# The fourth sequence's logits ahead of the first expert block, and its dispatch ahead of the first result

## The chip, the cores and the metric

The kernel runs on one core of a Trainium2 chip. The metric is the device time of one execution in microseconds (us), the median of three runs of the same program. The matmul engine is called TensorE (PE in the profile), the others VectorE (DVE), ScalarE (ACT), GpSimd (POOL) and SyncE (SP).

## What is computed

Four sequences of 512 tokens with 128 features each, all in float32. First a mixing layer, then a layer of eight experts of which each token uses two; both with a normalisation ahead of them and one behind.

```python
x = x + _layernorm(_L0_attn_ref(_layernorm(x), ...))      # mixing along the sequence, decayed, causal
x = x + _layernorm(_L0_ffn_ref(_layernorm(x), ...))

def _L0_ffn_ref(x, router_w, w1, w2):
    logits = xt @ router_w
    probs = softmax(logits)
    top_p, top_i = top_k(probs, 2)
    for e in range(8):
        gate_e = sum(where(top_i == e, top_p, 0.0))
        hidden = gelu(xt @ w1[e], approximate=True)
        out = out + gate_e[:, None] * (hidden @ w2[e])
```

## The kernel before

The 2048 tokens lie in 16 tiles of 128. The mixing layer is done sequence by sequence with matmuls against a Toeplitz matrix of decay powers. For each sequence the kernel then normalises the tokens (`normalise`, ScalarE), turns the four tiles (`turn_tokens`, TensorE), copies them out of the matmul's memory (`n3t_copy`, ScalarE), multiplies them with the router (`logits`), finds the two best experts on VectorE (`route`), and ranks the tokens within each expert on TensorE (`ranks`). VectorE ends `route` with the row that each of the 2 x 512 tokens takes in a table in device memory (`slots`), which has a region for each expert. GpSimd writes the rows there with eight indirect DMAs for a sequence (`dispatch`, L384 to L393), one for each of four tiles and two choices. A pair of tile and choice is called a lot.

The experts work on blocks of 128 rows of one expert's region. There are 39 blocks. For each block SyncE loads the rows (`load_block`, L276 to L282, after a register load of the row's address), TensorE turns them (`turn_rows`), ScalarE copies them (`rows_out`), VectorE copies the expert's first weights (`fetch`), TensorE multiplies (`up`), ScalarE applies gelu (`gelu`), TensorE multiplies with the second weights (`down`), VectorE multiplies with the gate (`gated`), and GpSimd writes the result row by row to another table (`send`, L419 to L426), once more an indirect DMA. A step i on TensorE (`step`, L668 to L673) turns block i+2, does `up` of block i+1 and `down` of block i.

The buffers of a block's rows (`xg`) and results (`y`) are rings of eight. A row of `xg` holds the address to which `send` writes, so `load_block(1, j)`, the load of block 8+j, waits until the send of block j has landed (semaphore `y_sent[j]`). Blocks 0 to 7 are taken from the first two sequences alone, blocks 8 to 15 from the first three, and the rest when all four are dispatched. Three tables (`batch_table`, VectorE) say which block has which expert and rows.

The order on each engine is written out by hand, and each engine's instructions run in that order:

- SyncE: the loads of blocks 0 to 7, then `load_block(1, 0)`, `load_block(1, 1)`, then `pad(0)` and `pad(1)`, then `pad(j)` and `load_block(1, j)` in turn for j from 2 to 7 (L290 to L304), then the loads of block 16 and on, which also wait for all pads to land. A pad is a DMA that fills the rest of an expert's region.
- GpSimd: `dispatch(0)`, `dispatch(1)`, `dispatch(2)`, then three sends, then two lots of sequence 3 ahead of each of sends 3 to 6, then the remaining sends (L415 to L438).
- TensorE: the router work of sequences 0 to 2, then 12 products without use (`warm_up`), the turns of blocks 0 and 1, `turn_tokens(3)`, `up` of block 0, `logits(3)`, and then the steps, with `ranks(3)` ahead of step RANKED_AFTER (L677 to L688).
- VectorE (L1035 to L1040): `fetch` of blocks 0 and 1, eight steps of the second table, `fetch(2, 2)`, which waits until `up` of block 0 has ended, and then `route(3)` in turn with the second table and the work of the first RANKED_AFTER blocks:

```python
fetch(0, 0)
fetch(1, 1)
some(second_table, 8)
fetch(2, 2)
run(route(3), blocks(range(RANKED_AFTER), 6), second_table)
run(blocks(range(RANKED_AFTER, RING), 2), batch_table(2))
```

- ScalarE (L532 to L544): `normalise(3, 2)`, the copies of blocks 0 and 1, `n3t_copy(3)`, a gelu without use that brings gelu's function table, the gelu of block 0, `rows_copy(3)`, then copies and gelus of the blocks, with the exponentials of `route(3)` (`exps(3)`, another function table) ahead of the turn RANKED_AFTER.

Of the kernel before, what the change touches and what calls it, by code (L numbers as in the profile page):

```python
# [27 lines left out]
EPS = 1e-5  # L28
WARMING = 14
WARMING_AGAIN = 12  # L30
RANKED_AFTER = 2
SENT_FIRST = 3
LOTS_PER_SEND = 2
LOWEST = -3e38
PIECES = ((0, 2), (2, 4), (4, 8), (8, 12), (12, 14), (14, 16))
ROOT_GUESS = 0x5f3759df
# [4 lines left out]
RING = 8  # L41
# [5 lines left out]
ROUNDS = BLOCKS // RING  # L47
# [13 lines left out]
def build(nc, x_in, keys_in, scalars_in, router_in, w1_in, w2_in, out, slots, returned):  # L61
    ctx = ExitStack()
    with ctx:
# [181 lines left out]
        def of_seq(s):  # L245
            return slice(CHUNKS * s, CHUNKS * (s + 1))

        def tiles_of(s):
            return range(CHUNKS * s, CHUNKS * (s + 1))
# [7 lines left out]
        def wait_normed(engine, first, done, s, tiles=CHUNKS):  # L257

            if s == 0:
                engine.wait_ge(first, tiles)  # L260
            else:
                engine.wait_ge(done, CHUNKS * (s - 1) + tiles)
# [65 lines left out]
        def _(pool):  # L328
# [55 lines left out]
            def dispatch(s, lots):  # L384

                pool.wait_ge(slots_done, s + 1)
                pool.wait_ge(gates_done, K * (s + 1))
                pool.wait_ge(rows_copied, s + 1)
                for c, k in lots:
                    t = CHUNKS * s + c  # L390
                    pool.indirect_dma_start(  # L391
                        out=slots, out_offset=bass.IndirectOffsetOnAxis(ap=slot_of[:, t, k:k + 1], axis=0),
                        in_=rows[:, t, k, :], in_offset=None).then_inc(dispatched[max(s - 1, 0)], 16)  # L393

            lots = [(c, k) for c in range(CHUNKS) for k in range(K)]
# [19 lines left out]
            dispatch(0, lots)  # L415
            dispatch(1, lots)
            dispatch(2, lots)

            def send(i, j):  # L419

                pool.wait_ge(y_done, i + 1 + PAIR)
                pool.sem_inc(sends, 1)
                pool.indirect_dma_start(  # L423
                    out=returned,
                    out_offset=bass.IndirectOffsetOnAxis(ap=xg[j][:, ADDR:ADDR + 1].bitcast(I32), axis=0),
                    in_=y[j][:], in_offset=None).then_inc(y_sent[j], 16)  # L426


            for j in range(SENT_FIRST):
                send(j, j)  # L430
            for j in range(SENT_FIRST, RING):
                dispatch(3, lots[LOTS_PER_SEND * (j - SENT_FIRST):LOTS_PER_SEND * (j - SENT_FIRST + 1)])
                send(j, j)
            with pool.Fori(1, ROUNDS) as r:
                for j in range(RING):
                    send(r * RING + j, j)
            for j in range(REST):
# [20 lines left out]
        def _(act):  # L458
# [9 lines left out]
            def normalise(s, n, dst, src, done, tiles=range(CHUNKS)):  # L468

                if (s, n) in ROOTS:  # L470
                    act.wait_ge(late_shift_done, s - 1)
                else:
                    act.wait_ge(shift_done[n], s)
                for t in tiles_of(s)[tiles.start:tiles.stop]:
                    act.activation(dst[:, t, :], src[:, t, :], ACT.Identity, bias=shift[n][:, t:t + 1],
                                   scale=rstd[n][:, t:t + 1]).then_inc(done, 1)
# [5 lines left out]
            def n3t_copy(s):  # L482
                act.wait_ge(n3t_mm, CHUNKS * (s + 1))
                act.activation(n3_t[:, s, :], n3t_ps[s % 2][:], ACT.Copy).then_inc(n3t_out, 1)  # L484

            def rows_copy(s):
                wait_normed(act, n3_first, n3_done, s)
                act.activation(rows[:, of_seq(s), 1, 0:D], n3[:, of_seq(s), :], ACT.Copy).then_inc(rows_copied, 1)

            def exps(s):  # L490
                act.wait_ge(ldif_done, 2 * (s + 1))
                act.activation(ex[:], ldif[:], ACT.Exp).then_inc(exp_done, 1)
# [27 lines left out]
            def rows_out(i, k):  # L520

                act.wait_ge(xgt_mm, i + 1)
                act.wait_ge(up_mm, i + 1)
                act.activation(xg_t[k % 2][:], xgt_ps[k % 2][:, 0:P], ACT.Copy).then_inc(xgt_out, 1)  # L524

            def gelu(i, k):
                act.wait_ge(up_mm, i + 1 + PAIR)
                act.wait_ge(down_mm, i + 1)
                act.activation(hid_t[k % 2][:].rearrange("p c t -> p (c t)"), up_ps[k % 2][:],  # L529
                               ACT.Gelu_apprx_tanh).then_inc(gelu_done, 1)  # L530

            normalise(3, 2, n3, x1, n3_done)  # L532
            rows_out(0, 0)
            rows_out(1, 1)
            n3t_copy(3)

            act.activation(warm[:], scalars[:, 0:1], ACT.Gelu_apprx_tanh)
            gelu(0, 0)
            rows_copy(3)
            for j in range(RING):  # L540
                if j == RANKED_AFTER:
                    exps(3)
# [20 lines left out]
        def _(pe):  # L563
# [6 lines left out]
            def warm_up(products):  # L570
                for _ in range(products):
                    pe.matmul(bank[5][:, 0:P], hankel[:, 0, :], hankel[:, 1, :], start=True, stop=True)  # L572
# [23 lines left out]
            def turn_tokens(s):  # L596
                for c in range(CHUNKS):
                    wait_normed(pe, n3_first, n3_done, s, c + 1)
                    pe.transpose(n3t_ps[s % 2][:, P * c:P * (c + 1)], n3[:, CHUNKS * s + c, :], ident[:]) \
                        .then_inc(n3t_mm, 1)  # L600

            def logits(s):
                if s:
                    pe.wait_ge(logits_out, s)
                pe.wait_ge(n3t_out, s + 1)
                for c in range(CHUNKS):
                    mm = pe.matmul(logit_ps[:, c, :], n3_t[:, s, P * c:P * (c + 1)], router[:],  # L607
                                   start=True, stop=True)
                mm.then_inc(logits_mm, 1)

            def ranks(s):

                pe.wait_ge(picks_done, s + 1)
                pe.matmul(rank_ps, below[:], picks[:, s, :, :], start=True, stop=False)  # L614
                for c in range(CHUNKS - 1):
                    pe.matmul(rank_ps[:, c + 1:, :], ones[:],
                              picks[:, s, c:c + 1, :].broadcast_to([P, CHUNKS - 1 - c, E]),
                              start=False, stop=c == CHUNKS - 2)
                for c in range(CHUNKS):
                    mm = pe.matmul(total_ps, ones[:], picks[:, s, c, :], start=c == 0, stop=c == CHUNKS - 1)  # L620
                mm.then_inc(rank_mm, 1)
# [18 lines left out]
            def turn_rows(i, r, j, k):  # L640

                pe.wait_ge(xg_loaded[j], r * 16 + 16)
                pe.wait_ge(xgt_out, i + 1)
                pe.transpose(xgt_ps[k % 2][:, 0:P], xg[j][:, 0:D], ident[:]).then_inc(xgt_mm, 1)  # L644

            def up(i, k):

                pe.wait_ge(w1_ready, i + 1 + PAIR)
                pe.wait_ge(xgt_out, i + 1 + PAIR)
                pe.wait_ge(gelu_done, i + 1)  # L650
                for c in range(FC):
                    mm = pe.matmul(up_ps[k % 2][:, P * c:P * (c + 1)], w1_now[k % 2][:, P * c:P * (c + 1)],  # L652
                                   xg_t[k % 2][:], start=True, stop=True)
                mm.then_inc(up_mm, 1)
# [19 lines left out]

            warm_up(WARMING_AGAIN)  # L677
            pe.wait_ge(table_done[0], 2)
            pe.wait_ge(w2_loaded, 16)
            turn_rows(0, 0, 0, 0)  # L680
            turn_rows(1, 0, 1, 1)
            turn_tokens(3)
            up(0, 0)
            logits(3)
            for j in range(RING):
                if j == RANKED_AFTER:
                    ranks(3)
# [15 lines left out]
        def _(dve):  # L703
# [202 lines left out]
            def run(*parts):  # L906

                parts = list(parts)
                while parts:
                    parts = [p for p in parts if next(p, "ended") != "ended"]  # L910
# [88 lines left out]
            def fetch(i, k):  # L999

                e = dve.value_load(block_expert[0:1, bass.ds(i, 1)], min_val=0, max_val=E - 1)
                dve.wait_ge(up_mm, i + 1)
                dve.tensor_copy(w1_now[k % 2][:], w1[:, bass.ds(e, 1), :].rearrange("p a f -> p (a f)")) \  # L1003
                    .then_inc(w1_ready, 1)
# [33 lines left out]
# [4 lines that stand above are left out]
# [60 lines left out]
```

## Time and profile before

| | |
|---|---|
| three runs | 180.04, 181.11, 181.34 us, median 181.11 us |
| profiled execution, first to last instruction (span) | 179.8 us |
| its own time | not given apart from the span; the shortest run is 0.24 us above the span |
| TensorE, VectorE, ScalarE, GpSimd busy | 66%, 54%, 35%, 55% of the span |
| mean granted TensorE clock | 0.815 of full speed |

All times in the rows below are microseconds from the start of the span. In a timeline a row is: start, duration, engine, line, operation, output and inputs, count, and in brackets how long the engine sat idle before it and what released it. A float32 product of 128 x 128 x 128 is recorded as two matmuls, so the eight matmuls of an `up` (L652) or a `down` (L663) are four products.

### The profile page before, as it was taken

How to read it: one execution, taken by the hardware profiler on the slowest of the kernel's cores; microseconds unless marked ns; L12 is line 12 of the kernel's file. 1: busy time of each engine (PE TensorE's matmuls, PEld its weight loads, DVE VectorE, ACT ScalarE, POOL GpSimd, SP SyncE). 2: the span in 40 equal slices, each digit the busy share in tenths (PEclk: the TensorE clock that was granted, in tenths of full speed). 3: DMA queues.
4: the chain of work that ended last, by engine and by line, in shares of the span. 5: the costliest groups of instructions: out<-in, count | busy, mean ns of one | idle time of the engine just before them, and what ended most of it. 6: DMA issues, size and time to landing. Idle time of an engine off the chain costs nothing.

```text
span 179.8 us, 3780 instructions
## 1 busy us (share of the span) xinstructions
PE 118.6 (66%) x861; PEld 109.5 (61%) x862; DVE 96.5 (54%) x459; ACT 63.7 (35%) x142; POOL 99.3 (55%) x151
## 2 busy tenths in 40 slices
PE   0696993164419199979994899999999998000000
PEld 0684772142319099979884899999999998000000
DVE  1694697989998404667443043443444343045950
ACT  3018612234200362744341144543544442003540
POOL 6358623567777770257777444654554645333850
PEclk9999999555555855999999699999999999655555
DMA  3600029971111252003423223222223201185061
GB/s 68 196 0 2 2 78 346 380 265 48 59 44 59 76 117 52 25 34 108 119 78 104 94 54 89 59 60 76 71 59 80 70 29 44 35 271 190 2 199 34
DMA packets 19022, 16.97 MB, mean 94 GB/s; under 512 B 2512, under 2 KB 15824, under 8 KB 19008
## 3 DMA queue, kind: packets, MB, share of 16 engines
q1 hardware_dynamic: 14368, 7.80, 16.8%
q0 software_dynamic: 2272, 4.69, 7.2%
q10 hardware_dynamic: 2368, 4.33, 6.9%
q8 instruction: 5, 0.08, 0.2%
q14 instruction: 9, 0.07, 0.1%
HBM read 10.07 MB, written 6.73 MB: 93 GB/s over the span
## 4 chain that ended last, share of the span: by engine, by line
PE 37%; DVE 20%; POOL 15%; DMA 12%; issue 9%; ACT 2%; SPq 1%; DVEq 0%; ACTq 0%; POOLq 0%
PE bank L652 16%; PE bank L663 14%; POOL slots_dram L391 6%; DMA yk<-returned_dram 4%; DMA returned_dram<-y,xg 3%; DMA xg<-slots_dram 3%; POOL rstd L377 2%; PE bank L644 2%; DVE normed L812 2%; PE bank L607 2%; POOL rstd L449 2%; DMA scalars<-scalars_dram 2%; DVE toep L732 2%; POOL returned_dram L423 1%; DVE st L763 1%
## 5 line engine op out<-in xcount | busy, mean ns | idle before, releaser
L423 POOL DMA_INDIRECT returned_dram<-y,xg x39 | 39.2, 1006 | 37.5 <-DVE y L1011 34.3
L652 PE MATMUL bank<-xg_t,w_now 128*128 128x128 f32 x312 | 45.1, 291 | 1.1 <-DVE w_now L1003 1.0
L663 PE MATMUL bank<-w,hid_t 128*128 x312 | 42.6, 282 | 0.0
L652 PEld LDWEIGHTS bank<-xg_t,w_now 128*128 128x128 f32 x312 | 40.8, 204 | 2.6 <-DVE w_now L1003 1.8
L663 PEld LDWEIGHTS bank<-w,hid_t 128*128 128x128 f32 x312 | 39.5, 198 | 0.1
L391 POOL DMA_INDIRECT slots_dram<-rows,slot_of x32 | 31.3, 979 | 10.3 <-issue 9.1
L529 ACT ACTIVATE hid_t<-bank 128x512 f32<-128x512 f32 x39 | 23.3, 597 | 28.0 <-PE bank L652 28.0
L1003 DVE COPY w_now<-w 128x512 f32 x39 | 17.0, 436 | 26.7 <-issue 14.5
L1011 DVE TENSOR_SCALAR y<-bank,xg 128x128 f32<-128x128 f32 x39 | 13.7, 350 | 26.1 <-PE bank L663 25.7
L524 ACT ACTIVATE xg_t<-bank 128x128 f32<-128x128 f32 x39 | 10.8, 277 | 23.1 <-PE bank L644 23.1
L644 PE MATMUL bank<-ident,xg 128*128 128x128 f32 x39 | 11.7, 300 | 7.7 <-DMA xg<-slots_dram 7.6
L558 ACT ACTIVATE mixed<-n,shift,rstd 128x128 f32<-128x128 f32 x14 | 5.9, 484 | 16.6 <-POOL shift L453 16.6
L644 PEld LDWEIGHTS bank<-ident,xg 128*128 128x128 f32 x39 | 6.0, 154 | 8.7 <-DMA xg<-slots_dram 4.8
L572 PE MATMUL bank<-hankel 128*128 128x128 f32 x52 | 10.6, 398 | 0.0
L572 PEld LDWEIGHTS bank<-hankel 128*128 128x128 f32 x52 | 10.5, 311 | 0.0
L614 PE MATMUL bank<-picks,below 128*128 128x32 bf16 x4 | 0.8, 200 | 13.9 <-DVE picks L879 13.9
L377 POOL TENSOR_TENSOR rstd<-ve,minus_half 128x4 f32<-128x4 f32 x9 | 9.2, 1023 | 0.8
L372 POOL TENSOR_SCALAR ve<-mv 128x4 f32<-128x4 f32 x9 | 2.0, 222 | 13.4 <-DVE mv L717 13.1
L583 PE MATMUL bank<-decay_m,n 128*128 128x512 f32 (+3 forms) x32 | 9.2, 434 | 0.0
L614 PEld LDWEIGHTS bank<-picks,below 128*128 128x128 bf16 x4 | 0.4, 103 | 14.1 <-DVE picks L879 14.1
L607 PEld LDWEIGHTS bank<-router,n_t 128*128 128x128 f32 x32 | 6.4, 295 | 3.0 <-issue 2.1
L607 PE MATMUL bank<-router,n_t 128*128 128x8 f32 x32 | 6.5, 331 | 2.2 <-ACT n_t L484 2.2
(126 smaller groups left out, 151.8 us busy)
## 6 DMA issues: line engine op xcount, KB each, us to landing
xg<-slots_dram SPq DMA_DIRECT2D x39, 65.0 KB, 2.0
w<-w_dram ACTq DMA_DIRECT2D x1, 2048.0 KB, 9.8
x<-x_dram SPq DMA_DIRECT2D x4, 256.0 KB, 5.6
yk<-returned_dram SPq DMA_DIRECT2D x4, 256.0 KB, 5.4
yk<-returned_dram SPq DMA_DIRECT2D x2, 512.0 KB, 7.1
returned_dram<-y,xg POOLq DMA_INDIRECT x39, 2.7
slots_dram<-pads SPq DMA_DIRECT2D x8, 65.0 KB
slots_dram<-rows,slot_of POOLq DMA_INDIRECT x32, 2.3
```

The lines of the kernel that those rows point to most:

```text
L377: pool.tensor_tensor(out=rstd[n][:, t], in0=ve[n][:, t], in1=minus_half[:], op=ALU.pow) \
L391: pool.indirect_dma_start(out=slots, out_offset=bass.IndirectOffsetOnAxis(ap=slot_of[:, t, k:k + 1], axis=0), in_=rows[:, t, k, :], in_off ...
L423: pool.indirect_dma_start(out=returned, out_offset=bass.IndirectOffsetOnAxis(ap=xg[j][:, ADDR:ADDR + 1].bitcast(I32), axis=0), in_=y[j][:] ...
L524: act.activation(xg_t[k % 2][:], xgt_ps[k % 2][:, 0:P], ACT.Copy).then_inc(xgt_out, 1)
L529: act.activation(hid_t[k % 2][:].rearrange("p c t -> p (c t)"), up_ps[k % 2][:], ACT.Gelu_apprx_tanh).then_inc(gelu_done, 1)
L572: pe.matmul(bank[5][:, 0:P], hankel[:, 0, :], hankel[:, 1, :], start=True, stop=True)
L607: mm = pe.matmul(logit_ps[:, c, :], n3_t[:, s, P * c:P * (c + 1)], router[:], start=True, stop=True)
L644: pe.transpose(xgt_ps[k % 2][:, 0:P], xg[j][:, 0:D], ident[:]).then_inc(xgt_mm, 1)
L652: mm = pe.matmul(up_ps[k % 2][:, P * c:P * (c + 1)], w1_now[k % 2][:, P * c:P * (c + 1)], xg_t[k % 2][:], start=True, stop=True)
L663: mm = pe.matmul(y_ps[k % 2][:, 0:D], hid_t[k % 2][:, c, :], w2[:, bass.ds(e, 1), c, :].rearrange("p a f -> p (a f)"), start=c == 0, stop= ...
L1003: dve.tensor_copy(w1_now[k % 2][:], w1[:, bass.ds(e, 1), :].rearrange("p a f -> p (a f)")) \
L1011: dve.tensor_scalar(y[j][:], y_ps[j % 2][:, 0:D], xg[j][:, GATE:GATE + 1], None, ALU.mult) \
```

## The change

Nothing is computed in another way; the order on three engines is another one. TensorE does `turn_tokens(3)` and `logits(3)` ahead of the 12 products without use, and so ahead of the turns of blocks 0 and 1; `ranks(3)` comes ahead of step 1 where it came ahead of step 2. ScalarE does `n3t_copy(3)` and `rows_copy(3)` ahead of the copies of blocks 0 and 1, and `exps(3)` one turn earlier. GpSimd does all eight lots of `dispatch(3)` right behind `dispatch(2)`, ahead of the first send; the sends of blocks 0 to 7 move into the loop. VectorE's text is the same, but for RANKED_AFTER: `route(3)` runs in turn with the result of block 0 alone. SyncE's text is the same.

```diff
-RANKED_AFTER = 2
-SENT_FIRST = 3
-LOTS_PER_SEND = 2
+RANKED_AFTER = 1
...
             dispatch(0, lots)
             dispatch(1, lots)
             dispatch(2, lots)
+            dispatch(3, lots)
...
-            for j in range(SENT_FIRST):
-                send(j, j)
-            for j in range(SENT_FIRST, RING):
-                dispatch(3, lots[LOTS_PER_SEND * (j - SENT_FIRST):LOTS_PER_SEND * (j - SENT_FIRST + 1)])
-                send(j, j)
-            with pool.Fori(1, ROUNDS) as r:
+            with pool.Fori(0, ROUNDS) as r:
                 for j in range(RING):
                     send(r * RING + j, j)
...
             normalise(3, 2, n3, x1, n3_done)
+            n3t_copy(3)
+            rows_copy(3)
             rows_out(0, 0)
             rows_out(1, 1)
-            n3t_copy(3)
 
             act.activation(warm[:], scalars[:, 0:1], ACT.Gelu_apprx_tanh)
             gelu(0, 0)
-            rows_copy(3)
...
+            turn_tokens(3)
+            logits(3)
             warm_up(WARMING_AGAIN)
             pe.wait_ge(table_done[0], 2)
             pe.wait_ge(w2_loaded, 16)
             turn_rows(0, 0, 0, 0)
             turn_rows(1, 0, 1, 1)
-            turn_tokens(3)
             up(0, 0)
-            logits(3)
```

## Rows read from the trace of the kernel before

**Rows 1.** The page's first line: span of the profiled execution.

```profile
span 179.8 us, 3780 instructions
```

**Rows 2.** Timeline of TensorE, 95 to 107 us: turns of blocks 13 to 16.

```profile
95.26 0.33 PE L644 MATMUL bank<-ident,xg 128*128 128x128 f32 x1 [1.25 <-DMA xg<-slots_dram]
...
99.70 0.47 PE L644 MATMUL bank<-ident,xg 128*128 128x128 f32 x1 [2.22 <-DMA xg<-slots_dram]
...
103.19 0.27 PE L644 MATMUL bank<-ident,xg 128*128 128x128 f32 x1
...
105.09 0.27 PE L644 MATMUL bank<-ident,xg 128*128 128x128 f32 x1
```

**Rows 3.** Chain that ended last, around 97 us: start, us, what.

```profile
94.35 2.70 DMA returned_dram<-y,xg
97.21 2.44 DMA xg<-slots_dram
```

**Rows 4.** Timeline of GpSimd: last lot of sequence 2, first send, first lot of sequence 3.

```profile
66.76 0.98 POOL L391 DMA_INDIRECT slots_dram<-rows,slot_of  x1 [0.30 <-issue]
72.77 0.96 POOL L423 DMA_INDIRECT returned_dram<-y,xg  x1 [5.02 <-DVE y L1011]
...
80.19 0.96 POOL L391 DMA_INDIRECT slots_dram<-rows,slot_of  x1 [0.30 <-DVE y L1011]
```

**Rows 5.** Timeline of SyncE's queue, 58 to 110 us.

```profile
59.95 20.36 SPq L282 DMA_DIRECT2D xg<-slots_dram  x10
...
84.89 0.36 SPq L282 DMA_DIRECT2D xg<-slots_dram  x1
...
87.17 0.36 SPq L282 DMA_DIRECT2D xg<-slots_dram  x1
...
99.46 10.16 SPq L282 DMA_DIRECT2D xg<-slots_dram  x7
```

**Rows 6.** Timeline of ScalarE: normalisations of sequences 2 and 3, a table load, the exponentials.

```profile
43.73 0.86 ACT L475 ACTIVATE rows<-x,shift,rstd 128x128 f32<-128x128 f32 x2
...
58.34 1.65 ACT L475 ACTIVATE rows<-x,shift,rstd 128x128 f32<-128x128 f32 x4 [6.70 <-DVE shift L801]
...
73.58 1.28 ACT L492 ACT_TABLE_LOAD   x1
74.88 0.23 ACT L492 ACTIVATE ex<-ldif 128x36 f32<-128x36 f32 x1
```

**Rows 7.** Timeline of TensorE: logits of sequence 2, the products without use.

```profile
45.90 1.85 PE L607 MATMUL bank<-router,n_t 128*128 128x8 f32 x8 [0.78 <-ACT n_t L484]
...
53.39 5.38 PE L572 MATMUL bank<-hankel 128*128 128x128 f32 x24
```

**Rows 8.** Timeline of VectorE: end of `route(2)`, `fetch(2, 2)`, `route(3)`.

```profile
52.91 0.18 DVE L879 TENSOR_TENSOR picks<-pick 128x32 bf16<-128x32 f32 x1
...
54.48 0.17 DVE L903 CAST slot_of<-slotf 128x8 int32<-128x8 f32 x1
...
66.49 0.43 DVE L1003 COPY w_now<-w 128x512 f32 x1 [4.37 <-PE bank L652]
67.89 0.19 DVE L843 COPY lg<-bank 128x32 f32<-128x32 f32 x1 [0.97 <-PE bank L607]
...
69.63 0.18 DVE L872 SCALAR_TENSOR_TENSOR rest<-pick,lg 128x32 f32<-128x32 f32 x1
71.61 0.35 DVE L1011 TENSOR_SCALAR y<-bank,xg 128x128 f32<-128x128 f32 x1 [1.79 <-PE bank L663]
...
73.17 0.19 DVE L879 TENSOR_TENSOR picks<-pick 128x32 bf16<-128x32 f32 x1
...
76.33 0.17 DVE L903 CAST slot_of<-slotf 128x8 int32<-128x8 f32 x1
```

**Rows 9.** Stretches: length, busy time by engine, granted clock, DMA share, GB/s.

```profile
95.00:96.00 1.00, 0.74 (x6) 0.72 (x7) 0.54 (x1) 0.28 (x1) 0.69 (x2) 1.00 0.37 124
...
99.50:100.00 0.50, 0.30 (x2) 0.30 (x2) 0.00 (x0) 0.00 (x0) 0.50 (x1) 0.51 0.33 131
```

## The prediction

> **What bounds the kernel now.** I read the page first, for the span of 179.8 us [rows 1], then the chain of work that ended last, then the timelines of the engines from 44 to 110 us, where the change lies. The views are to be read from the end backwards. From step 13 on, TensorE is the bound: step 13 begins at 103.19 and step 14 at 105.09, 1.90 us later, and no wait stands ahead of either turn [rows 2]. The chain keeps this pace to the last block. So the change is worth what it moves the beginning of step 13, and nothing else in its stretch counts.
>
> What sets that beginning? Ahead of step 12, TensorE sat idle for 2.22 us, for the load of block 14 [rows 2]. The chain goes from there to that load, issued at 97.21, and to send 6, begun at 94.35, whose landing released it [rows 3]. From the beginning of a send to the load's issue it is 2.86 us, and from there to the turn at 99.70 it is 2.49 [rows 2, 3]. Send 6 was late because of GpSimd's queue: it was idle for 5.02 us until the first send at 72.77, although the last lot of sequence 2 had begun at 66.76; lots of sequence 3 came from 80.19 [rows 4], between the sends, one operation each 1.26 us (0.96 and 0.30 idle). Step 12 then ran at the lower clock and took 3.49 us.
>
> A second chain lies close behind: SyncE's queue. Its tenth load, block 9, ended at 59.95 + 20.36 = 80.31. Three pads come then, and the load of block 10 ended at 84.89 + 0.36 = 85.25, 4.94 us later. Each further pair of pad and load takes 2.28 (84.89 to 87.17) where nothing waits, and block 15 was loaded at 99.46 [rows 5].
>
> **The change, part by part.**
>
> TensorE, up to the first block. The normalisation of sequence 2 ended at 43.73 + 0.86 = 44.59 [rows 6] and its logits at 45.90 + 1.85 = 47.75 [rows 7], 3.16 later. That of sequence 3 ends at 58.34 + 1.65 = 59.99 [rows 6], so `logits(3)` ends near 63.15; before, VectorE could copy the result from 67.89 on [rows 8]. But the 12 products now stand behind it. They took 5.38 us [rows 7], 0.22 for each of 24 matmuls, against 0.11 of a full-clock step (1.90 for 17 or so). TensorE has hardly worked in the 5 us ahead of them in both kernels, so I take 5.38 again, less 0.2 for the overlap with the logits: turn 0 is at 68.3. If all ran at the full clock it would be 65.6; that is the lower end. The loads of blocks 0 and 1 were issued from 59.95 on [rows 5] and take 2.44 [rows 3], so nothing else holds the turn.
>
> VectorE. It can't use the early logits. `fetch(2, 2)` stands ahead of `route(3)` in its queue and waits for `up` of block 0: it sat idle for 4.37 us on that before [rows 8], and will again. Turn and copy take some 0.6, `up` 0.9 (half of a step without its turn), the fetch begins about 0.15 later and holds VectorE for 0.43: the logits are copied at 70.4, where it was 67.89 [rows 8]. From that copy to the end of L872 it is 69.81 - 67.89 = 1.92, in turn with the table's steps as before, so 72.3. Then comes the result of block 0. ScalarE ends its two copies at 69.2, loads gelu's table (1.28 for a load [rows 6]), and ends the gelu at 71.2; `down` ends at 72.2. So the result begins at 72.4. From it to `picks` it is 73.17 - 71.61 = 1.56, so 74.0; from `picks` over the ranks to the end of `slot_of` it is 54.65 - 52.91 = 1.74 in sequence 2, where the exponentials were there in time [rows 8]. The slots are known at 75.7, against 76.50 before [rows 8]. Moving the logits ahead by 4.7 us buys 0.8 there. `ranks(3)`, now ahead of step 1, waits for `picks` from 72.2 to 74.2; step 1 is queued behind it. That costs nothing at the end as long as steps 1 to 5 are through before block 8 comes: 5 x 1.90 from 74.6, and some 2 for the late `fetch(3)`, are done near 86, and even at 3.49 a step near 92.
>
> The exponentials. ScalarE ends the gelu of block 1 near 72.3, loads the table and has them at 73.9, ahead of the ranks. The load ended at 73.58 + 1.28 = 74.86 and the exponentials began at 74.88, 0.02 later [rows 6].
> The Trainium skill, "ScalarE: Activation LUTs", What ACT_TABLE_LOAD costs, gives a change of table an estimated 2.66 us, a drain of 1.38 included; by it the exponentials would end near 75.3 and the forecast would be some 1.0 us longer. The trace's 0.02 shows no such drain here, so I go by the row.
>
> GpSimd. It begins 0.8 after its release (the result ended at 71.96 [rows 8], the send began at 72.77 [rows 4]): the first lot is at 76.5, 3.7 ahead of the 80.19 of before. But all eight now stand ahead of send 0. 8 x 1.26 = 10.1, so send 0 begins at 86.6, where it began at 72.77, and send 1 at 87.85. By the queue alone send 6 comes at 86.6 + 6 x 1.26 = 94.2, as it did at 94.35 [rows 3], so the later sends are not what ends last any more. That sends 0 to 7 now stand in the loop I count as nothing: at most the register's step for each, which lies within the 0.30 between two operations.
>
> SyncE. The load of block 8 waits for send 0: 86.6 + 2.86 = 89.45, turned at 91.95. The load of block 9 follows send 1, at 90.7. Queued behind it are all eight pads and the loads of blocks 10 to 15, which before were under way from 81 on. 90.7 + 4.94 + 5 x 2.28 = 107.05 for the load of block 15, and step 13 begins 2.49 later, at 109.55. TensorE is there by then: step 6 from 91.95 at the lower clock (3.49), possibly step 7 too, then 1.90 each, end between 106.9 and 108.5. The loads from block 16 on wait for the last pad, issued near 105.9; landing like a load (2.44), with 0.5 to the next issue and 2.49 to the turn, that is 111.3, even with step 14 at 111.45.
>
> The sum: 109.55 - 103.19 = 6.36, so **+6.4 us**. The span goes from 179.8 to 186.2. The page gives no time around the span; the shortest of the three runs, 180.04, is 0.24 above it and the median 1.3. I put the difference on the median: 181.1 + 6.4 = **187.5 us**. Its bounds: turn 0 at 65.6 takes 2.7 off (+3.7); a first block at the lower clock adds 1.8 for its `up` and `down`, and exponentials that come late 0.5 (+8.7). The likeliest case's own range is 184.8 to 189.8.
>
> **The rivals.**
>
> First, not slower: the early logits do reach GpSimd early. This needs `route(3)` to run under the 12 products, and decides if the slots are known by about 68: 63.15 and the pieces of the route without its waits, 1.92 + 1.2 + 1.74, are 68.0. Then the lots begin at 68.8, in the idle time of 5.02 [rows 4], send 0 at 78.9, block 9 is loaded at 83.0 and block 15 at 99.35, as before, but TensorE no longer runs a step at the lower clock ahead of step 13, which begins at 101.85: -1.3, 179.8 us. Against it speaks the row of `fetch(2, 2)` with its 4.37 us.
>
> Second, milder: the pads go faster than 1.14 apiece when nothing interrupts them, and TensorE is the bound from step 6 on: 91.95 + 3.49 + 6 x 1.90 = 106.84, +3.7, 184.8 us. Against it: the pair took 2.28 with nothing waited for [rows 5].
>
> Third, worse: the repeated waits for loads put TensorE at the lower clock for all of steps 6 to 12: 91.95 + 7 x 3.49 = 116.4, +13.2, 194.3 us. Against it: after a wait of 1.25 us the clock stayed at 1.00, and only after the 2.22 it was 0.51 [rows 2, 9]; here the waits are 2.28 - 1.90 = 0.4.
> [...]
>
> **Chances.** The forecast 0.72, the first rival 0.13 (half of it faster by over 1%), the second 0.09, the third 0.06. About 1% is what a measurement of this kernel can tell from no change, as its three runs lie 0.7% apart. Faster by over 1% has 0.06, within 1% 0.08 (the other half and a little of the second rival), slower 0.86. The range is 183.0 to 190.5: it holds the forecast with its bounds and the second rival, and leaves out the first and the third.
>
> **What would show it.** In the changed profile turn 0 stands near 68.3, `fetch(2, 2)` near 70.0 and still ahead of the logits' copy, the end of `slot_of` near 75.7, eight lots without a send from 76.5, send 0 near 86.6, a wait of TensorE of 6 us or more ahead of step 6, then turns of blocks 10 to 15 some 2.28 apart, and step 13 near 109.5. I am wrong if the lots begin ahead of 70, if SyncE's pairs take under 2 us, or if TensorE begins step 13 within 2 us of 103.19.

## The result, and the profile after

The changed kernel takes 186.57 us in the median of four runs, the kernel before 180.6 in the same comparison: a ratio of 1.032, with a 95% interval of 1.024 to 1.040. It is slower. Two further comparisons on other chips, among the experiments below, gave 1.051 (1.039 to 1.062) and 1.050 (1.040 to 1.060). The ratios are not those of the medians given: executions of the kernel before spread from 176.6 to 181.6 us there, and those over 1.5% above the fastest are left out of a ratio. The profiled execution of the changed kernel has a span of 185.2 us and took 187.0, so 1.8 us lie around a span; the span of before was 179.8 [rows 1].

The timeline of VectorE after the change, from the fetch of block 2's weights to the end of `route(3)`. Line numbers are those of the changed kernel, some six lower than before.

```profile
69.91 0.43 DVE L997 COPY w_now<-w 128x512 f32 x1 [7.66 <-PE bank L646]
70.26 0.18 DVE L837 COPY lg<-bank 128x32 f32<-128x32 f32 x1
...
72.10 0.35 DVE L1005 TENSOR_SCALAR y<-bank,xg 128x128 f32<-128x128 f32 x1
...
73.64 0.19 DVE L873 TENSOR_TENSOR picks<-pick 128x32 bf16<-128x32 f32 x1
...
75.17 0.17 DVE L897 CAST slot_of<-slotf 128x8 int32<-128x8 f32 x1
```

The fetch still stands ahead of the logits' copy, and VectorE now waits 7.66 us for it where it waited 4.37 [rows 8]. The logits were on TensorE near 63, and were copied at 70.26. The slots are known at 75.34, 1.2 us earlier than the 76.50 of before.

The timeline of TensorE after the change, 61 to 112 us: logits, products without use, the first turn, the ranks, and the turns of blocks 8, 10, 14, 15 and 16.

```profile
61.42 1.85 PE L601 MATMUL bank<-router,n_t 128*128 128x8 f32 x8 [0.78 <-ACT n_t L478]
63.12 5.00 PE L566 MATMUL bank<-hankel 128*128 128x128 f32 x24
67.95 0.38 PE L638 MATMUL bank<-ident,xg 128*128 128x128 f32 x2
...
73.89 0.19 PE L608 MATMUL bank<-picks,below 128*128 128x32 bf16 x1 [1.89 <-DVE picks L873]
...
90.26 0.33 PE L638 MATMUL bank<-ident,xg 128*128 128x128 f32 x1 [4.13 <-DMA xg<-slots_dram]
...
97.07 0.33 PE L638 MATMUL bank<-ident,xg 128*128 128x128 f32 x1 [1.15 <-DMA xg<-slots_dram]
...
106.01 0.33 PE L638 MATMUL bank<-ident,xg 128*128 128x128 f32 x1
...
108.64 0.33 PE L638 MATMUL bank<-ident,xg 128*128 128x128 f32 x1 [0.41 <-DMA xg<-slots_dram]
...
111.26 0.33 PE L638 MATMUL bank<-ident,xg 128*128 128x128 f32 x1 [0.40 <-DMA xg<-slots_dram]
```

Step 14 (the turn of block 16) begins at 111.26, where it began at 105.09 [rows 2]: 6.17 us later. From the turn of block 10 on, the turns stand 2.17 to 2.63 us apart, where TensorE alone needs 1.90 [rows 2]: they follow the loads. The timeline of GpSimd shows why the loads are late: the last lot of sequence 2, the first and last lot of sequence 3, and send 0.

```profile
66.91 0.96 POOL L389 DMA_INDIRECT slots_dram<-rows,slot_of  x1 [0.30 <-issue]
75.78 0.96 POOL L389 DMA_INDIRECT slots_dram<-rows,slot_of  x1 [7.91 <-DVE slot_of L897]
...
84.83 0.95 POOL L389 DMA_INDIRECT slots_dram<-rows,slot_of  x1 [0.30 <-issue]
86.08 0.96 POOL L422 DMA_INDIRECT returned_dram<-y,xg  x1 [0.30 <-issue]
```

GpSimd sits idle for 7.91 us, does eight lots, and begins send 0 at 86.08, where it was 72.77 [rows 4]. Sends 0 to 5 then follow 1.26 us apart, so the loop that they now stand in costs nothing. SyncE's queue shows what that moves:

```profile
60.07 30.03 SPq L280 DMA_DIRECT2D xg<-slots_dram  x10
91.27 3.02 SPq L285 DMA_DIRECT2D slots_dram<-pads  x3
95.03 0.36 SPq L280 DMA_DIRECT2D xg<-slots_dram  x1
...
106.20 5.91 SPq L280 DMA_DIRECT2D xg<-slots_dram  x4
```

The load of block 9 ends at 90.10 where it ended at 80.31, the load of block 15 is at 106.20 where it was at 99.46 [rows 5]. From the load of block 10 to that of block 15 five pairs of pad and load take 106.20 - 95.03 = 11.17, or 2.23 each. The chain of waits around the last of them:

```profile
87.35 2.21 DMA returned_dram<-y,xg
89.76 0.34 SPq L280
...
105.11 3.15 DMA slots_dram<-pads
108.57 0.28 SPq L276
...
109.38 1.83 DMA xg<-slots_dram
111.26 0.33 PE bank L638
```

It runs from send 1 through SyncE's pads and loads to the last pad, whose landing releases the load of block 16. The whole stretch from 89.76 to 105.11 is one queue's issuing.

Of the 6.17 us, 5.4 are left in the span. The third result load at the end took longer before than after; the timeline of VectorE has the sum that waits for it, first before the change, then after it.

```profile
158.68 0.42 DVE L1056 TENSOR_TENSOR n<-yk 128x256 f32<-128x256 f32 x1 [6.06 <-DMA yk<-returned_dram]
...
163.62 0.69 DVE L1056 TENSOR_TENSOR n<-yk 128x512 f32<-128x512 f32 x1 [2.60 <-DMA yk<-returned_dram]
```

```profile
165.17 0.43 DVE L1050 TENSOR_TENSOR n<-yk 128x256 f32<-128x256 f32 x1 [6.14 <-DMA yk<-returned_dram]
...
169.08 0.69 DVE L1050 TENSOR_TENSOR n<-yk 128x512 f32<-128x512 f32 x1 [1.57 <-DMA yk<-returned_dram]
```

The first sum comes 6.49 us later, the third 5.46: 1.03 us of wait is gone there. The change has no part in that load's size or order. In two later profiles of before its wait was 1.56 and 2.25 us, in two of after 2.72 and 2.17, so this microsecond is spread between executions.

### The profile page after: what moved, and what is told of

It is laid out like the page before. It is cut to its first block, busy times and chain, and to the rows that moved or that the text cites. A ratio compares the mean times of both kernels' runs of the same rounds, so it can differ in the third digit from the quotient of the medians.

```text
span 185.2 us, 3786 instructions
## 1 busy us (share of the span) xinstructions
PE 118.1 (64%) x861; PEld 107.5 (58%) x862; DVE 96.2 (52%) x459; ACT 63.6 (34%) x142; POOL 100.0 (54%) x151
## 4 chain that ended last, share of the span: by engine, by line
PE 35%; DVE 24%; DMA 11%; issue 9%; POOL 8%; SPq 7%; ACT 2%; DVEq 0%; ACTq 0%; POOLq 0%
PE bank L646 13%; PE bank L657 12%; DMA yk<-returned_dram 3%; DMA x<-x_dram 3%; PE bank L566 3%; DVE normed L806 3%; DMA returned_dram<-y,xg 2%; POOL rstd L375 2%; PE bank L601 2%; SPq L284 2%; PE bank L638 2%; SPq L285 2%; PE bank L593 2%; DMA slots_dram<-pads 2%; POOL rstd L443 2%
## 5 line engine op out<-in xcount | busy, mean ns | idle before, releaser
L646 PE MATMUL bank<-xg_t,w_now 128*128 128x128 f32 x312 | 43.8, 286 | 0.4 <-issue 0.3
L646 PEld LDWEIGHTS bank<-xg_t,w_now 128*128 128x128 f32 x312 | 39.5, 199 | 1.6 <-issue 1.1
L593 PE MATMUL bank<-ident,rows 128*128 128x128 f32 x16 | 5.9, 437 | 6.1 <-ACT rows L469 6.0
L566 PE MATMUL bank<-hankel 128*128 128x128 f32 x52 | 9.6, 368 | 0.0
L566 PEld LDWEIGHTS bank<-hankel 128*128 128x128 f32 x52 | 9.5, 285 | 0.0
```

## Experiments

The theory: the loss is GpSimd's eight lots ahead of send 0, carried on by SyncE's queue, and the early logits gain little as VectorE's queue holds them. The main rival: the early logits themselves, with the products that now follow them ahead of block 0, make the loss.

**The order alone.** The changed kernel with GpSimd's queue as before:

```diff
-            dispatch(3, lots)
...
+            for j in range(SENT_FIRST):
+                send(j, j)
+            for j in range(SENT_FIRST, RING):
+                dispatch(3, lots[LOTS_PER_SEND * (j - SENT_FIRST):LOTS_PER_SEND * (j - SENT_FIRST + 1)])
+                send(j, j)
+            with pool.Fori(1, ROUNDS) as r:
```

> TensorE's and ScalarE's order as after the change, GpSimd's queue as before it. Theory (the eight lots ahead of send 0 make the loss): send 0 near 73 us, block 8 loaded in time, no wait of TensorE ahead of step 6. Sends 1 and 2 follow results that are about 2 us later than before (step 1 ends near 78.2, where it ended at 73.7), so send 6 and the turn of block 14 come 1.5 to 2.8 us later than the 99.70 of before: ratio to before 1.008 to 1.016. Rival (the early logits and the products behind them make the loss): a ratio near 1.03, as after the change.

Measured: a ratio of 1.011 (1.003 to 1.019). Block 14 is turned at 102.21, 2.5 us later than the 99.70 of before [rows 2]. TensorE's timeline in this run, the turns of blocks 8 and 14:

```profile
85.95 0.27 PE L644 MATMUL bank<-ident,xg 128*128 128x128 f32 x1
...
102.21 0.33 PE L644 MATMUL bank<-ident,xg 128*128 128x128 f32 x1 [2.16 <-DMA xg<-slots_dram]
```

Nothing waits ahead of block 8. The order alone costs about 2 us (median 181.50 against 179.51), and not the 6 or more of the whole change.

**The lots alone.** The kernel before with the changed GpSimd queue:

```diff
+            dispatch(3, lots)
...
+            with pool.Fori(0, ROUNDS) as r:
```

> GpSimd's queue as after the change, all else as before it. Theory: the slots are known near 76.5 us as before, eight lots from 77.2, send 0 near 87.3, some 1.2 us later than after the change, and SyncE's pads and loads as much later; step 14 near 112.4 and a ratio to before of 1.033 to 1.045, no better than the whole change. Rival (the early logits make the loss): 1.00 to 1.01.

Measured: 1.040 (1.031 to 1.050). It is as slow as the whole change, without the early logits; the rival falls. The first lot was at 74.37, not at 77.2, as TensorE ran at the higher clock from `logits(3)` on in this execution (ranks at 71.20, 73.66 in the profile of before); so step 14 came at 110.13, not at 112.4. TensorE's timeline, the turns of blocks 8 and 16:

```profile
88.95 0.47 PE L640 MATMUL bank<-ident,xg 128*128 128x128 f32 x1 [7.90 <-DMA xg<-slots_dram]
...
110.13 0.27 PE L640 MATMUL bank<-ident,xg 128*128 128x128 f32 x1
```

**The pads ahead.** The changed kernel, with SyncE's pads out of the way of the loads:

```diff
-            load_block(1, 0)
-            load_block(1, 1)
             sp.wait_ge(pad_rows_done, 1)
-            pad(0)
-            pad(1)
-            for j in range(2, RING):
+            for j in range(RING):
                 pad(j)
+            for j in range(RING):
                 load_block(1, j)
```

> After the change, but SyncE issues all eight pads ahead of the loads of blocks 8 to 15. Theory (SyncE's queue behind the late load of block 8 sets the beginning of step 14): the pads go from about 77 to 86 us, under the wait for send 0; block 8 is turned near 90.3 as after the change, but the loads then follow the sends, 1.27 us apart, and TensorE runs at its own pace: step 13 near 105 (108.64 after the change), step 14 near 107 (111.26), ratio to before 1.008 to 1.016. Rival (TensorE's wait for block 8 alone sets the end, the pads lie beside it): as after the change, 1.03.

Measured: 1.024 (1.014 to 1.035). By the trace the step is as expected: SyncE's queue and then the turns of blocks 8, 9, 15 and 16 on TensorE.

```profile
76.38 8.61 SPq L285 DMA_DIRECT2D slots_dram<-pads  x8
87.47 26.90 SPq L280 DMA_DIRECT2D xg<-slots_dram  x16
```

```profile
89.47 0.48 PE L635 MATMUL bank<-ident,xg 128*128 128x128 f32 x1 [5.60 <-DMA xg<-slots_dram]
93.16 0.30 PE L635 MATMUL bank<-ident,xg 128*128 128x128 f32 x1
...
104.61 0.27 PE L635 MATMUL bank<-ident,xg 128*128 128x128 f32 x1
106.51 0.27 PE L635 MATMUL bank<-ident,xg 128*128 128x128 f32 x1
```

Block 8 waits 5.60 us, and behind it no load is late: step 13 is at 104.61 (108.64 after the change) and step 14 at 106.51 (111.26), 4.75 us earlier. The profiled run took 182.08 us, the changed kernel's 187.0, a gain of 4.9. The ratio came out above the expected 1.008 to 1.016, because two of the four runs took 184.4 us; what differs in those was not profiled. By ratio alone this run doesn't part theory and rival. By the trace it does. Of the 4.75 us, 0.8 were there before the pads could matter: the products took 4.34 us in this execution (5.00 in that of after), so block 8 was turned at 89.47 and not at 90.26. From there to step 14 it is 17.04 us, where it was 21.00 after the change: the order of pads and loads in SyncE's queue carried some 4.0 us of the loss.

**The route ahead of the fetch.** The changed kernel, with VectorE's `route(3)` where the early logits can be used:

```diff
             rows_copy(3)
+            exps(3)
             rows_out(0, 0)
...
             warm_up(WARMING_AGAIN)
+            ranks(3)
             pe.wait_ge(table_done[0], 2)
...
-            fetch(2, 2)
-            run(route(3), blocks(range(RANKED_AFTER), 6), second_table)
-            run(blocks(range(RANKED_AFTER, RING), 2), batch_table(2))
+            run(route(3), second_table)
+            fetch(2, 2)
+            run(blocks(range(RING), 2), batch_table(2))
```

> After the change, but VectorE runs the whole route of sequence 3 ahead of the fetch of block 2's weights; the ranks stand behind the products without use and the exponentials ahead of ScalarE's copies of blocks 0 and 1. Theory (the route behind that fetch is why the early logits don't reach GpSimd): slots known near 69.6 us (75.3 after the change), first lot near 70.3, send 0 near 80.4, everything behind it on SyncE 5.8 us earlier than after the change, step 14 near 105.5: ratio to before 1.00, from 0.993 to 1.007. Rival (lots ahead of the sends cost their ten us wherever they begin): a ratio above 1.02.

Measured: 1.011 (1.007 to 1.015), a little above the expected. The lots begin at 69.73 and send 0 at 80.04, as expected; GpSimd's timeline:

```profile
69.73 0.96 POOL L389 DMA_INDIRECT slots_dram<-rows,slot_of  x1 [1.58 <-DVE slot_of L895]
...
80.04 0.96 POOL L422 DMA_INDIRECT returned_dram<-y,xg  x1 [0.30 <-issue]
```

TensorE's timeline, the turn of block 16:

```profile
104.62 0.27 PE L637 MATMUL bank<-ident,xg 128*128 128x128 f32 x1
```

Step 14 is at 104.62, 6.64 us ahead of the changed kernel. The rival of this run asked for a ratio above 1.02, and falls: eight lots that begin 6 us earlier leave a loss of some 2 us (181.43 against 179.51), and not ten. The ratio missed although step 14 came 0.9 us earlier than expected. A part of the reason is that the kernel before reached step 14 at 103.57 and 104.03 in two later profiles (below), and not at the 105.09 of the profile read first; where the rest comes from isn't shown.

**Without the 12 products.** The changed kernel, with the products taken out; their results are read by nobody.

```diff
-WARMING_AGAIN = 12
+WARMING_AGAIN = 0
```

> After the change without the 12 products, whose results nobody reads. Theory (they stand ahead of up of block 0, and so ahead of the route, the lots and send 0): turn 0 near 63 us at the lower clock, slots known near 72.3, first lot 72.9 (75.78 after the change), send 0 and SyncE's queue 2.9 us earlier, so 2 to 3 us less than the changed kernel: a ratio to before of 1.012 to 1.022. Rival (the products pay for themselves by the clock): no better than the changed kernel, 1.03 or more.

> The changed kernel once more, to stand beside the others of this call. Every theory: a ratio to before of 1.024 to 1.040, the interval of the first comparison; eight lots without a send, step 14 near 111 us.

Measured on one chip: the changed kernel once more 187.51 us, ratio 1.051 (1.039 to 1.062), above the expected, with step 14 at 110.18; without the products 183.62, ratio 1.028 (1.016 to 1.040). The ratio stood above the expected 1.012 to 1.022, as did the changed kernel's beside it; against that kernel the products cost 3.9 us, not 2 to 3. The first lot is at 71.73 and step 14 at 106.23, the turn of block 16 in TensorE's timeline:

```profile
106.23 0.33 PE L638 MATMUL bank<-ident,xg 128*128 128x128 f32 x1 [0.59 <-DMA xg<-slots_dram]
```

The clock that the products buy for blocks 0 and 1 doesn't pay for their place ahead of block 0. So they are a part of the loss of the whole change, and not the main one, as the lots alone make one of the same size with the products in their old place.

**Early route and early pads together, then with the sends mixed in.** The edits of the pads ahead and of the route ahead of the fetch in one kernel, and after that this on GpSimd:

```diff
-            dispatch(3, lots)
...
-            with pool.Fori(0, ROUNDS) as r:
+            dispatch(3, lots[0:5])
+            for j in range(3):
+                send(j, j)
+                dispatch(3, lots[5 + j:6 + j])
+            for j in range(3, RING):
+                send(j, j)
+            with pool.Fori(1, ROUNDS) as r:
```

> The early route of the run e4_route_early and the early pads of e3_pads_first together. Theory (the two queues, GpSimd's lots ahead of send 0 and SyncE's pads between the loads, each hold their own part): block 8 turned near 84.3 us as with the early route alone, pads done by then, no wait of TensorE behind it; step 14 near 100 to 101.5, where the early route alone gave 104.62 and the changed kernel 111.26: a ratio to before of 0.975 to 0.99. Rival (once the lots begin early, the pads lie beside other work): 1.01, as with the early route alone.

> As e5_early_pads, but GpSimd does five lots, then send 0, a lot, send 1, a lot, send 2, a lot, and the rest of the sends. Theory: send 0 near 76 us, the load of block 8 behind the pads near 80.3, no wait of TensorE ahead of step 6 (near 82.3), step 14 near 97.7: a ratio to before of 0.955 to 0.975, faster than both kernels. Rival (what is left is not GpSimd's queue): the same as e5_early_pads.

> The early route, the early pads and the mixed sends once more, for a closer interval: a ratio to before of 0.962 to 0.982.

Measured: 0.990 (0.978 to 1.001) for both edits, not clear of no change. In the profiled run, with 178.88 us the longest of its four, step 14 is at 102.39, some 1 us later than expected, as block 8 came at 85.81 and most of step 6 ran at the lower clock. With the sends mixed in, 174.36 us and 0.972 (0.962 to 0.982); once more with five rounds, 174.2 us and 0.980 (0.971 to 0.989). This version is faster than both kernels. TensorE's timeline, the turns of blocks 8, 10 and 16:

```profile
82.55 0.33 PE L639 MATMUL bank<-ident,xg 128*128 128x128 f32 x1
...
86.95 0.32 PE L639 MATMUL bank<-ident,xg 128*128 128x128 f32 x1 [0.38 <-DMA xg<-slots_dram]
...
98.69 0.27 PE L639 MATMUL bank<-ident,xg 128*128 128x128 f32 x1
```

The wait for block 8 is gone, and step 14 is at 98.69 (97.7 was expected), 6.4 us ahead of the first profile of before and 5.5 ahead of the mean of its three (below).

**Before and after once more.** The unchanged kernels, for the spread between executions:

> The kernel before, profiled once more, since its span in the last two calls was 176 to 178 us where the profile read for the prediction had 179.8. Theory (the clock in blocks 0 and 1 and in step 12 differs between executions): turn of block 2 or ranks(3) up to 2.5 us earlier at the higher clock (ranks near 71.2 where the first profile has 73.66), first lot and step 14 earlier by as much, step 14 near 102.5 to 104. Rival (the stretch behind step 14 is what differs): step 14 near 105.1 again and the difference behind it.

> The same once more, for a second execution. Theory: wherever turn 2 to turn 4 come at the higher clock, step 14 comes earlier by the same amount; where they come at the lower one, as in the first profile, step 14 is near 105.

> The changed kernel with five rounds beside the others of this call: a ratio to before between 1.032 and 1.051, the two medians so far; its own spans near 185, as they hardly differ between calls.

Measured: the changed kernel 187.27 us, ratio 1.050 (1.040 to 1.060), with step 14 at 111.83. The kernel before: 179.26 and 180.2 us, step 14 at 103.57 and 104.03. The half of the theory about ranks(3) fell: the ranks stood at 73.61 and 73.18, as in the first profile. The half about step 12 held in the first of the two: TensorE's timeline, turns of blocks 14 and 15, and the stretches around the wait.

```profile
99.63 0.33 PE L644 MATMUL bank<-ident,xg 128*128 128x128 f32 x1 [2.12 <-DMA xg<-slots_dram]
101.68 0.27 PE L644 MATMUL bank<-ident,xg 128*128 128x128 f32 x1
```

```profile
99.00:100.00 1.00, 0.37 (x2) 0.35 (x3) 0.00 (x0) 0.01 (x1) 0.69 (x2) 1.00 0.26 74
100.00:101.00 1.00, 1.00 (x10) 1.00 (x10) 0.00 (x0) 0.28 (x2) 0.69 (x2) 1.00 0.38 127
```

A wait of 2.12 us left the clock at 1.00, and step 12 took 2.05 us, not 3.49 [rows 2]. In the second the waits ahead of blocks 14 and 15 were 1.21 and 1.48 us, with no step at the lower clock either. So 1.1 to 1.5 us of the first profile's step 14 belonged to that execution. Over three profiles each, step 14 is at 111.09 after (111.26, 110.18, 111.83) and 104.23 before (105.09, 103.57, 104.03): 6.9 us.

## Why the prediction was right

The forecast was 187.5 us and +6.4; the first comparison gave 186.57 and +6.0, the two later ones 187.51 and +8.4, 187.27 and +7.6. In the first profile step 13 came at 108.64 where 109.55 was forecast, step 14 at 111.26 where it was 111.45. The path was the forecast's: logits held by VectorE's fetch, eight lots ahead of send 0, then SyncE's queue; the sizes of several terms were off, in both directions.

**TensorE up to block 0.** Turn 0 was forecast at 68.3 and came at 67.95. The products took 5.00 us, not 5.38, as the clock rose in their last part. The prediction took TensorE as hardly working in the 5 us ahead of them; after the change 3.5 us of turns and logits of sequence 3, from 59.02 on, stood right there.

**VectorE.** This was the step that decided between the forecast and the first rival, and it held: the early logits waited for `fetch(2, 2)`. Forecast 70.4 for the copy, 72.4 for the result, 74.0 for `picks`, 75.7 for the slots; measured 70.26, 72.10, 73.64 and 75.34. The run with the early route shows that the place of the fetch is the cause. The first rival's own price was mis-sized: with the route early and SyncE's queue unchanged it gave 1.011 and not 179.8 us.

**The exponentials.** ScalarE's load of the other table ended at 71.54 + 1.28 = 72.82 and the exponentials began at 73.03, released by VectorE; the drain of 1.38 us that the prediction weighed didn't stand between, and the ranks, which waited for `picks` until 73.89, were the later ones.

```profile
71.54 1.28 ACT L486 ACT_TABLE_LOAD   x1
73.03 0.23 ACT L486 ACTIVATE ex<-ldif 128x36 f32<-128x36 f32 x1 [0.20 <-DVE ldif L850]
```

**GpSimd.** The term 8 x 1.26 = 10.1 held: 86.08 - 75.78 = 10.3. Its start after the slots was mis-sized, 0.8 against 0.44. The run with the lots alone shows that this queue by itself makes a loss of that size.

**SyncE.** The term from a send's start to the load's issue was mis-sized: 2.86 against 2.39 (86.08 to 88.47), and the one from there to the turn, 2.49 against 1.79 (88.47 to 90.26). SyncE's queue, the loads of blocks 8 and 9:

```profile
88.47 1.62 SPq L280 DMA_DIRECT2D xg<-slots_dram  x2
```

So block 8 was turned 1.7 us ahead of the forecast's 91.95, and the sign of a wait of 6 us or more ahead of step 6 failed: it was 4.13. The forecast didn't hang on it, as the loads behind it were later than TensorE. The pairs took 2.23, not 2.28, the first stretch a little more than 4.94 (95.39 - 90.10 = 5.29). With the slots 0.4 us earlier, step 13 came 0.9 us ahead of the forecast. At step 14 the loads of block 16, which the prediction put even with TensorE, came last by 0.4, since the last pad needed 3.15 us to land where 2.44 was assumed. That they came at 111.26 and so close to the forecast's 111.3 is luck in part: the pad went 0.8 earlier, its landing and the step to the next issue (1.12, not 0.5) took 1.3 longer, and from there to the turn it was 0.6 shorter. The second rival, pads that don't hold the loads, didn't come about by itself, and its reason fell: with nothing between them the eight pads of the pads-first run still took (8.61 - 0.33) / 7 = 1.18 us apiece, not less than 1.14. That run brought its condition about by order, and TensorE was then the bound from step 6 on, as that rival has it: 89.47 + 3.69 + 6 x 1.91 = 104.6, the 104.61 measured.

**The clock.** The forecast put step 6 at the lower clock from its beginning, and argued that it falls after 2.2 us and holds after 1.25. That reading was too simple. After the 4.13 us wait for block 8 the stretches show:

```profile
90.00:91.00 1.00, 0.74 (x7) 0.74 (x8) 0.00 (x0) 0.28 (x1) 0.84 (x1) 1.00 0.35 113
91.00:92.00 1.00, 1.00 (x9) 1.00 (x8) 0.00 (x0) 0.47 (x1) 0.86 (x1) 0.69 0.34 105
92.00:93.00 1.00, 1.00 (x7) 1.00 (x7) 0.00 (x0) 0.13 (x1) 0.69 (x2) 0.50 0.42 128
```

The clock was still at 1.00 when the work resumed and fell a good microsecond later, in the middle of step 6, though nothing waited then. It cost nothing at step 13, as the loads were later still. The third rival, in which short waits for loads hold the clock down, didn't come about: with waits of 0.4 us ahead of the turns of blocks 15 and 16 the steps ran at 1.00.

**The sum.** It took the step 13 of one profile of before, at 103.19. That profile had a step 12 at the lower clock, which two later ones lacked: they reach step 13 at 101.68 and 101.98. After the change it stood at 108.64, 107.52 and 109.78. The means lie 6.4 apart, the forecast's own figure, but that is luck: it put step 13 after the change 0.9 us too late, and took one of before that lay 0.9 behind the mean, so the two misses cancel. At step 14 the loss is 6.9, and the spans of the same three profiles each lie 7.0 apart (178.5 and 185.5); what the first pair gave back behind step 14 was the load with its spread of a microsecond. Why the first comparison gave 1.032 and the two later ones 1.050 stays open: the kernel before was faster there (its medians 179.1 and 179.64 against 180.6), the changed one a little slower (187.51 and 187.27 against 186.57), and more than the step at the lower clock may differ between those chips.

## What to carry to other kernels

Work that is moved ahead on one engine gains only what the next queue can use: here VectorE held early logits for seven microseconds behind a copy that waited for the later work. A batch of DMAs put ahead of a result in the same queue delays that result by its whole length, here ten microseconds, of which some seven were left at the end because a ring waited for the result. A second in-order queue behind the ring kept the delay and spread it over its own loads: look in that queue for work that could be done during the wait. The same batch begun six microseconds earlier, with the results the ring needs mixed in and the pads done in the wait, made the kernel 2 to 3% faster than before.

## What was not expected of the hardware

After waits of TensorE of 2.22, 2.12, 2.16 and 4.13 us the granted clock was 0.51 at once in the first, stayed at 1.00 in the second and third (the third is block 14 in the run with the order alone), and fell only a microsecond after the work had resumed in the fourth. In another execution of the changed kernel a wait of 3.87 us ahead of block 8 left it at 0.50 when the work resumed at 90.77, and step 6 and most of step 7 ran at that:

```profile
90.00:91.00 1.00, 0.23 (x1) 0.23 (x2) 0.00 (x0) 0.00 (x0) 0.69 (x2) 0.50 0.30 99
```

The length of one wait didn't tell whether the next step ran at 2.4 or at 1.2 GHz; the same step of the same kernel took 3.49 or 2.05 us.
